# Moving statistics, routing, sums, projection pieces and the v copy to other slots of an attention loop

### Which function is being tuned?

```python
h = ssm_kernel(x, ...)                       # (8, 256, 512)
h = concatenate([h, txt], axis=1)            # (8, 384, 512)
h = h + attention(layernorm(h))              # 16 query heads, 4 key/value heads, head size 32, rotary
h = h + moe(layernorm(h))

# attention, per sequence
scores = einsum('bhqd,bhkd->bhqk', q, k) * HD ** -0.5
out = einsum('bhqk,bhkd->bhqd', softmax(scores), v)      # then @ Wo.T

# moe: softmax over 64 logits, top 6, at most 64 tokens per expert (in token order)
logits = x @ gate_w.T
topk_w, topk_i = top_k(softmax(logits), 6)
pos = place of the token in its expert's queue;  valid = pos < 64
y = down(silu(gate(x)) * up(x)), summed over the 6 experts with weights topk_w * valid
return y + (silu(x @ sw_gate) * (x @ sw_up)) @ sw_down
```

### What does the change do?

Only the attention phase is changed; no arithmetic is added or removed. What moves is this:

- Values of a group: the products with ones (the sums) now come first and those with v after them, six steps over four slots (2, 2, 1, 1) instead of three slots; v has three buffers instead of two.
- VectorE's divide is split: the transposes and the reciprocal of the sums run at the third slot of a group (`invert_sums`), the product at the first slot of the next group.
- The copy of v (ScalarE) stands ahead of the slot's exponential.
- Statistics of the next sequence: slot 4 instead of 6. Routing: slots 4, 5 and 6 instead of 5, 6, 9 and 10. TensorE's places product: slot 6 instead of 8. GpSimd's places: slot 7 instead of 10.
- The twelve pieces of the output projection: slots 9 to 15 instead of 9 to 14; the residual sums at slots 11 and 14 and slot 0 of the next iteration. The split of the attention output (`DIVIDED`) moves by one or more slots.

```diff
--- before.py
+++ after.py
@@ -462,7 +462,7 @@
         qb = sb("at_qb", [P, NTILE, SEQ], BF16)
-        vv = sb("at_v", [P, 2, NT, NKV * HD])
+        vv = sb("at_v", [P, 3, NT, NKV * HD])
         QT = sb("at_QT", [QR, NH + NKV, SEQ], F32R)
@@ -505,7 +505,8 @@
         mrow_ready = sem("mrow_ready")
-        scores_ready, probs_ready, pv_done = sem("scores_ready"), sem("probs_ready"), sem("pv_done")
+        scores_ready, probs_ready = sem("scores_ready"), sem("probs_ready")
+        sums_done, pv_done = sem("sums_done"), sem("pv_done")
         divide_step, o_ready, ohi_ready, olo_ready = sem("divide_step"), sem("o_ready"), sem("ohi_ready"), sem("olo_ready")
@@ -527,10 +528,13 @@
         KV_SLOT = {2: 0, 3: 1, 5: 2}
-        OUT_FROM = 9
-        OUT_SLOT = {OUT_FROM + 1: 0, OUT_FROM + 3: 1, OUT_FROM + 5: 2}
+        OUT_FIRST = {9: 0, 10: 2, 12: 5, 13: 7, 14: 8, 15: 10}
+        OUT_SECOND = {9: 1, 10: 3, 11: 4, 12: 6, 14: 9, 15: 11}
+        RESIDUAL_SLOT = {11: 0, 14: 1}
+        VALUE_STEPS = {0: (0, 1), 1: (2, 3), 2: (4,), 3: (5,)}
         TURN_SLOT = {2: (0, 1), 3: (2, 3)}
-        DIVIDED = {0: (-2,), 4: (-1,), NH - 1: (0, 1)}
+        DIVIDED = {0: (-4, -3), 1: (-2,), 5: (-1,)}
+        DIVIDE_STEPS = 3
         STACK = 16 * (2 * 6 + P // HD)
@@ -640,18 +644,22 @@
-                if not 0 <= G < NKV * B or q >= 2 * NT:
+                if not 0 <= G < NKV * B:
                     return
                 b, g = G // NKV, G % NKV
-                kt, sums = q % NT, q // NT
+                kt, sums = q % NT, 1 - q // NT
                 if q == 0:
                     pe.wait_ge(probs_ready, REP * (G + 1))
+                    wait(pe, divide_step, DIVIDE_STEPS * (G - 1) + 1 if G else 0)
+                if q == NT:
                     pe.wait_ge(v_copied, NT * (b + 1))
...
                 for j in range(REP):
-                    w = ones[:, :] if sums else vv[:, b % 2, kt, HD * g:HD * (g + 1)]
+                    w = ones[:, :] if sums else vv[:, b % 3, kt, HD * g:HD * (g + 1)]
                     m = T.matmul(ps[HD * j:HD * (j + 1), 3 + sums, 0:SEQ], w, PT[:, (REP * G + j) % RING, kt, :],
                                  start=(kt == 0), stop=(kt == NT - 1))
+                if q == NT - 1:
+                    m.then_inc(sums_done, 1)
                 if q == 2 * NT - 1:
@@ -695,6 +703,8 @@
                     pe.wait_ge(qlo_ready, NTILE * a + i - 2)
+                if i == 2:
+                    wait(pe, pos_read, a - 2)
                 for s in range(NT):
@@ -743,9 +753,8 @@
                 for n in range(NH):
-                    G, q = NKV * b + n // REP - 1, 2 * (n % REP)
+                    G, steps = NKV * b + n // REP - 1, VALUE_STEPS[n % REP]
                     units = range(PER_SLOT * (n - RAW_FROM), PER_SLOT * (n - RAW_FROM + 1)) if nxt and n >= RAW_FROM else ()
-                    pieces = range(2 * (n - OUT_FROM), 2 * (n - OUT_FROM + 1)) if prev and OUT_FROM <= n < OUT_FROM + 6 else ()
                     if main:
@@ -759,19 +768,21 @@
                         turn_heads(a, 2)
-                    values(G, q)
+                    for q in steps[0:1]:
+                        values(G, q)
+                    if prev2 and n == 4:
+                        logits(d)
+                    if prev2 and n == 6:
+                        places(d)
                     for u in units[2:4]:
                         raw(a, u)
-                    if prev2 and n == 8:
-                        places(d)
-                    for i in pieces[0:1]:
-                        project_out(c, i)
+                    if prev and n in OUT_FIRST:
+                        project_out(c, OUT_FIRST[n])
                     if nxt and n == 0:
...
                         turn_x(a, 3)
-                    values(G, q + 1)
-                    if prev2 and n == 4:
-                        logits(d)
+                    for q in steps[1:2]:
+                        values(G, q)
                     if nxt and n in KV_SLOT:
@@ -783,8 +794,8 @@
                         raw(a, u)
-                    for i in pieces[1:2]:
-                        project_out(c, i)
+                    if prev and n in OUT_SECOND:
+                        project_out(c, OUT_SECOND[n])
@@ -826,25 +837,25 @@
                 for n in range(NH):
+                    if nxt and n - 1 in KV_SLOT:
+                        s = KV_SLOT[n - 1]
+                        act.wait_ge(kv_ready, NT * a + s + 1)
+                        act.wait_ge(rope_k, NT * a + s + 1)
+                        if s == 0:
+                            wait(act, pv_done, NKV * (a - 2))
+                        A.activation(vv[:, a % 3, s, :], ps[:, 6, P:2 * P], ACT.Copy).then_inc(v_copied, 1)
                     if main:
...
                             A.activation(xT[:, 0, k, :], ps[:, 5 + k % 2, 0:SEQ], ACT.Copy).then_inc(xhi_ready, 1)
-                    if prev2 and n == 5:
+                    if prev2 and n == 4:
                         act.wait_ge(logits_ready, d + 1)
...
                         x2_copied(d, TURN_SLOT[n][0])
-                    if nxt and n - 1 in KV_SLOT:
-                        s = KV_SLOT[n - 1]
-                        act.wait_ge(kv_ready, NT * a + s + 1)
-                        act.wait_ge(rope_k, NT * a + s + 1)
-                        if s == 0:
-                            wait(act, pv_done, NKV * (a - 1))
-                        A.activation(vv[:, a % 2, s, :], ps[:, 6, P:2 * P], ACT.Copy).then_inc(v_copied, 1)
                     if prev2 and n in TURN_SLOT:
@@ -860,7 +871,7 @@
                         bf16_heads(a, NTILE - 1)
-                    if prev2 and n == 6:
+                    if prev2 and n == 5:
                         act.wait_ge(gmax_ready, d + 1)
@@ -955,16 +966,21 @@
-            def divide(G):
+            def invert_sums(G):
...
                     return
-                dve.wait_ge(pv_done, G + 1)
+                dve.wait_ge(sums_done, G + 1)
                 wait(dve, o_ready, G)
...
                      divide_step)
+
+            def divide(G):
+                if not 0 <= G < NKV * B:
+                    return
+                dve.wait_ge(pv_done, G + 1)
                 wait(dve, olo_ready, G - NKV + 1)
@@ -986,7 +1002,7 @@
             def routing(d, n):
-                if n == 5:
+                if n == 4:
                     dve.wait_ge(lg_copied, d + 1)
@@ -996,7 +1012,7 @@
                     link(V.tensor_copy(mf[:], mi[:]), route_step)
-                if n == 6:
+                if n == 5:
                     for s in range(NT):
@@ -1008,13 +1024,13 @@
                     V.tensor_tensor(mask[:], mask[:], threes[:, :, 2], ALU.add).then_inc(mask_ready, 1)
-                if n == 10:
+                if n == 6:
                     dve.wait_ge(gexp_ready, NT * (d + 1))
...
                     ins.then_inc(score_rows, 1)
-                if n == 9:
+                if n == 6:
                     dve.wait_ge(pos_ready, d + 1)
@@ -1039,14 +1055,17 @@
                         row_maximum(a, u)
-                    if prev and n - 1 in OUT_SLOT:
-                        residual(c, OUT_SLOT[n - 1])
-                    if n % REP == REP - 1 and n < RAW_FROM:
-                        divide(NKV * b + n // REP - 1)
+                    if n % REP == 0:
+                        divide(NKV * b + n // REP - 2)
+                    if prev and n in RESIDUAL_SLOT:
+                        residual(c, RESIDUAL_SLOT[n])
+                    if nxt and a + 1 < B and n == 4:
+                        statistics(a + 1)
                     if nxt and n == 0:
...
                     if prev2 and n == 0:
+                        residual(d, NT - 1)
                         statistics2(d)
@@ -1057,14 +1076,12 @@
                             q_lo(a, i)
-                    if nxt and a + 1 < B and n == 6:
-                        statistics(a + 1)
                     if prev2:
...
                         row_maximum(a, u)
-                    if n % REP == REP - 1 and n >= RAW_FROM:
-                        divide(NKV * b + n // REP - 1)
+                    if n % REP == REP - 2:
+                        invert_sums(NKV * b + n // REP - 1)
                     for u in units[4:]:
@@ -1115,9 +1132,9 @@
                         rope_sum(a, KV_SLOT[n - 1])
-                    if nxt and a + 1 < B and n == 7:
+                    if nxt and a + 1 < B and n == 4:
                         inverse_deviation(a + 1)
-                    if prev2 and n == 10:
+                    if prev2 and n == 7:
                         places(d)
```

### Where does the old version spend its time?

How to read it: one execution, slowest core, us unless ns; L and a number is a source line. 1 busy time by engine, 2 the same in 40 slices (tenths; PEclk the granted TensorE clock), 3 DMA queues, 4 the chain that set the end, 5 groups by cost and what they waited for, 6 DMA issues and landing times. The chain is left out here.

```text
span 1619.6 us, 23852 instructions
## 1 busy us (share of the span) xinstructions
PE 1315.0 (81%) x9072; PEld 827.1 (51%) x9072; DVE 747.6 (46%) x1658; ACT 397.0 (25%) x660; POOL 424.8 (26%) x455
## 2 busy tenths in 40 slices
PE   3095788898888888899888501999999999999994
PEld 2095443535344444535344401667676666766662
DVE  7983557564666656565653213222222233222330
ACT  3111214334343333424243102111111111111110
POOL 3000100202115142342534762122222222222221
PEclk8598768999798888989799655999999999999997
DMA  3023221314241404223233406979797989889882
GB/s 102 0 56 83 56 57 38 77 38 115 60 96 52 115 29 103 72 59 96 60 96 100 149 23 171 322 264 315 259 332 241 312 267 323 268 289 289 254 246 33
DMA packets 131629, 239.54 MB, mean 148 GB/s; under 512 B 59976, under 2 KB 65880, under 8 KB 131544
## 3 DMA queue, kind: packets, MB, share of 16 engines
q1 hardware_dynamic: 116024, 214.16, 42.2%
q0 software_dynamic: 15520, 24.22, 7.4%
HBM read 175.66 MB, written 38.90 MB: 132 GB/s over the span
## 5 line engine op out<-in xcount | busy, mean ns | idle before, releaser
L947 DVE TENSOR_REDUCE at_maxes<-at_ps 128x1 f32<-128x384 f32 x384 | 195.8, 552 | 97.2 <-PE at_ps L665 93.7
L805 ACT ACTIVATE bulk<-at_ps 128x1152 f32<-128x1152 f32 x128 | 144.6, 1130 | 352.0 <-PE at_ps L637 350.8
L1329 PE MATMUL mo_ps<-mo_x2s,mo_sgu 128*117 128x384 f32 (+1 forms) x1152 | 220.9, 344 | 0.0
L1329 PEld LDWEIGHTS mo_ps<-mo_x2s,mo_sgu 128*117 128x117 f32 (+1 forms) x1152 | 198.6, 181 | 13.3 <-issue 13.1
L1550 POOL DMA_INDIRECT out_rows<-mo_y,mo_scatter_ix x64 | 91.3, 1427 | 405.2 <-DMA out_rows<-mo_y,mo_scatter_ix 198.3
L1130 POOL DMA_INDIRECT slot_table<-at_toki,at_si x144 | 141.5, 982 | 50.4 <-issue 46.5
L665 PE MATMUL at_ps<-at_qb 32*128 32x384 bf16 x384 | 105.9, 384 | 32.1 <-DVE at_maxes L947 18.9
L628 PE MATMUL at_ps<-WxT,at_xT 128*128 128x512 f32 (+1 forms) x576 | 114.2, 351 | 11.4 <-ACT at_v L847 9.6
L1093 POOL TENSOR_TENSOR at_oTs<-at_oT,at_oTs 128x384 fp32r<-128x384 f32 x32 | 31.9, 1010 | 300.4 <-ACT at_oTs L821 300.4
L628 PEld LDWEIGHTS at_ps<-WxT,at_xT 128*128 128x128 f32 x576 | 90.2, 193 | 39.3 <-issue 25.0
L1343 PE MATMUL mo_ps<-mo_sd,mo_hs 117*128 117x512 f32 (+1 forms) x432 | 105.5, 398 | 3.6 <-DVE mo_so L1492 3.6
(11 more groups left out here) (198 smaller groups left out, 1653.9 us busy)
## 6 DMA issues: line engine op xcount, KB each, us to landing
mo_wgu<-in_L_ffn_w_gate SPq DMA_DIRECT2D x32, 704.0 KB
mo_wgu<-in_L_ffn_w_up SPq DMA_DIRECT2D x32, 704.0 KB
bulk<-in_L_ffn_w_gate SPq DMA_DIRECT2D x32, 704.0 KB, 7.2
bulk<-in_L_ffn_w_up SPq DMA_DIRECT2D x32, 704.0 KB, 8.5
mo_wd<-in_L_ffn_w_down SPq DMA_DIRECT2D x32, 512.0 KB
bulk<-in_L_ffn_w_down SPq DMA_DIRECT2D x32, 512.0 KB, 5.3
at_QT<-at_qhi SPq DMA_DIRECT2D x64, 192.0 KB
rows_scores<-at_x SPq DMA_DIRECT2D x8, 864.0 KB, 3.9
```

What stands on the lines that cost most here:

```text
L805: A.activation(PT[:, N % RING, :, :], ps[:, 0:NT, 0:SEQ], ACT.Exp, scale=float(HD) ** -0.5)\
L947: V.tensor_reduce(maxes[:, half, s, h:h + 1], ps[:, 5 + u % 2, 0:SEQ], AX.X, ALU.max, negate=True)\
L1329: m = M.matmul(ps[0:SW[c], 5 + g, 0:SEQ], sgu[:, wa, g, k, SO[c]:SO[c] + SW[c]], x2s[:, xa, k, :], start=(k3 == 0), stop=(k3 == 3 * KC - 1))
```

### How fast was the old version?

| | before |
|---|---|
| time, median of 3 | 1626.85 us (1623.62 to 1636.61) |
| time of the profiled execution | 1621.48 us |
| its span | 1619.6 us |
| mean granted TensorE clock | 0.874 |
| TensorE matmuls busy | 1315.0 us, 81% |
| VectorE busy | 747.6 us, 46% |
| ScalarE busy | 397.0 us, 25% |
| GpSimd busy | 424.8 us, 26% |

### Did it help?

The edit saved 1.6% of the run time.

| | before | after |
|---|---|---|
| time, median of 10 executions each | 1625.8 us (1619.01 to 1636.61) | 1601.18 us (1596.79 to 1603.38) |
| ratio, 95% interval | | 0.9843 (0.9820 to 0.9865) |
| time of the profiled execution | 1621.48 us | 1602.41 us |
| its span | 1619.6 us | 1600.7 us |
| mean granted TensorE clock | 0.874 | 0.882 |

The ratio of 0.9843 is 25 us. The two profiled executions are 18.9 us of span apart, a little less, and what follows divides those.

What follows compares the result with a forecast made beforehand. TensorE, busy about 80 of each 92 us iteration, was taken to set the loop's length, GpSimd's scatters the phase's end. Sum: 1627 - 38 - 20 + 23 = 1592 us, taken as 1596 us, range 1568 to 1622 us.

Steps and rivals of the forecast that it cites:

- TensorE's wait at slot 7 for the lower part of the split heads (at_qlo): Attention loop, slot 7: of 3.7 us an iteration 1 us stays, 2.7 us saved, as VectorE's work ahead moves or is split.
- The wait for the last row maxima at slot 0: Attention loop, slot 0: the 1.8 us wait goes, 1.6 us saved an iteration, as no divide stands between the maxima.
- The wait for ScalarE's copy of v: Attention loop: TensorE's 1.4 us wait an iteration for at_v goes, since the copy moves ahead of the exponential.
- The third residual in slot 0: Attention loop, slot 0: the residual moved there puts the second norm about 1 us later an iteration.
- Idle time in all: Attention loop: the wait terms sum to 5.4 us less an iteration, about seven times that with the first iterations, 38 us.
- The waits for the row maxima within an iteration: Attention loop, source line L665: of 2.2 us an iteration perhaps 0.7 us goes.
- The clock: TensorE's clock drops to 0.57 and 0.62 in an iteration; staying up gives 7 us, counted as 3 us, 20 us in all.
- The tail: Behind the last batch: scatters wait for GpSimd's places step in two iterations, nine each, so the last ends 23 us later.
- new waits: Allowance for moved work bringing new waits: 1596 us taken instead of the summed 1592 us.

### Why the prediction came out in its range, and which terms were off

The kernel went from 1626 to 1601 us (ratio 0.9843); 1596 us had been forecast, in a range of 1568 to 1622. Main cause of the gain: VectorE's divide no longer stands whole in front of work that TensorE waits for. Splitting it, with the sums multiplied ahead of the values and spread over four slots, takes 32 us (by the medians) to 34 us (by the ratio, 0.9791) off the kernel when it is the only thing changed; that it is the divide, and not the new places of the values, is read from the waits that went and not from a run of its own. Moving statistics and routing alone takes 10 to 11.5 us (0.9929). Against this stands a longer tail: with only GpSimd's step that turns places into slots put back, the changed kernel took 1582 us, so the new place of that step costs 19 to 21 us.

- **TensorE's wait at slot 7 for the lower part of the split heads (at_qlo), which VectorE computes (forecast: 2.7 us less an iteration).** Right: 24.2 us over the seven iterations became 4.6 us, 2.8 us each. Both parts are needed for it: either alone on the old kernel left 14.0 or 16.1 us.
- **The wait for the last row maxima at slot 0 (forecast: 1.6 us less).** Right in itself, 10.8 us became none; the next pair of transposes then waits for VectorE's part of the transposed input (at_xT) instead, 5.0 us against 1.4.
- **The wait for ScalarE's copy of v (at_v; forecast: goes, 1.4 us less). This step failed.** It went, 9.6 to 0.2 us, but the copy now stands ahead of the exponential and waits for VectorE's rope, and the scores wait for that exponential: 1.4 us in all before, 9.5 after. One wait was exchanged for another. With the copy put back behind the exponential the changed kernel was even 8 to 10 us faster (1592.96 us).
- **The third residual in slot 0 (forecast: puts the second norm 1 us later).** TensorE's wait for the second norm (x2) grew by the amount forecast, from 1.9 to 9.7 us up to the tail, but only about half of it can be the residual's. With pieces and residuals put back it was still 5.0 us, and with the values and the divide moved alone, all residuals in their old slots, 6.1 us. The price of pieces and residuals together is nearer twice the 7 us forecast: without their move the changed kernel took 1589.24 us, 12 us less by the medians and 15 us by the ratios.
- **Idle time in all (forecast: 5.4 us an iteration, 38 us).** Measured: 4.0 us less in each of four full iterations, and 28 us in all (85.1 to 57.0 us). The missing 10 us are about what the v copy was credited with; a new wait for the routing mask, 3.7 us, had not been forecast either. The waits for the row maxima within an iteration fell by 8.0 us instead of the 5 us forecast (18.9 to 10.9 us).
- **The clock (forecast: 3 us an iteration, 20 us).** In the four full iterations it gave more than that, 4.4 us of busy time each. In the five full iterations the mean clock was 0.83 to 0.88 before, and 0.94 to 0.98 after in four and 0.91 in the fifth. What failed is the step from one iteration to seven alike: the first iteration with scores went the other way, 0.84 to 0.68, and gave back 8 us, so that only 12 us were left. Its clock was 0.84 with only values and divide moved, 0.85 with only statistics and routing moved, and 0.68 to 0.78 in the changed kernel and the four that put one of its moves back.
- **The tail (forecast: 23 us longer).** It is 25.0 us longer in the profiled execution, but the sum is right in part by luck. The reason given, GpSimd's places step ahead of all scatters of a batch, makes some 18 of the 25 us: with that step alone put back the tail fell from 124.0 to 105.7 us. Of these, 13.6 us are in the last round, where GpSimd's idle wait ahead of the step is 19.6 us instead of 5.05, and 4.8 us in the round before; 11.5 us had been forecast for each. The other 7 us had no term in the forecast: ScalarE's copy of a last part of the attention output now stands behind its copy of the logits, and GpSimd, which needs it ahead of its scatters, comes to them later. With values and divide alone the tail grew by 2.7 us, with statistics and routing alone by 7.1 us, each time by as much as that step of GpSimd was later. The Trainium skill, "DMA: Bandwidth & Descriptors", section "SWDGE vs HWDGE vs iDMA", says that a GpSimd core computes the descriptors of the DMAs that GpSimd issues; the traces fit this, with GpSimd busy for 0.97 us with each scatter and 1.28 us from start to start.

The terms of the forecast summed to 35 us less, and 31 us less was taken as the number; the medians give 25 us. In the two profiled executions the measured terms come to 28 + 12 - 25 = 15 us, and 3.8 us outside the loop and the tail make it 18.9 us. So idle time and clock together were 18 us too large, and that the number lies within 5 us of the median is partly luck: 4 us had been taken off for new waits, and the medians are 6 us further apart than the profiled executions.

The two parts measured alone add up to 2.8% and the changed kernel with GpSimd's step put back gains 2.87%. That is not proof of plain addition, because this kernel also holds the v copy and the moved pieces, which cost 0.6 and 0.9% when they are taken from the change one at a time.

What stays open: why the clock is higher with the v copy behind the exponential; why it is lower in the first iteration with scores; which of pieces and residuals costs the 12 to 15 us; and which part of the step with values and divide gives its gain. That ScalarE's copy makes the last 7 us of the tail is read from the traces of four kernels; no run moved it alone. The change with all three costly moves put back together was not tried.

### What carries over to other kernels?

When a step is moved in one engine's list, read what stands behind it on that engine in the prologue and in the last rounds as well: GpSimd's places step cost nothing in the full iterations and some 20 us at the end, where no other work fills the time, and a copy of ScalarE that came to stand behind that of the logits cost another 7 us there. An order that lets ready work run ahead of a step that waits is the better one. Split a chain whose first half is ready early (sums, reciprocal) from the half that must wait, so that only the short half stands before urgent work. A wait that is taken away counts only if nothing behind the moved step now waits in its place: follow the engine that does the move, not just the one that waited.

### What did the runs show of the hardware?

The granted clock of the same work is not the same in each kernel. Iteration 0 holds the same instructions in the change and in the kernel with GpSimd's places step put back, as that step begins only two iterations later. The change, then the other:

```profile
218.87:294.22 75.35, 68.57 (x340) 33.51 (x339) 42.79 (x97) 26.41 (x36) 5.70 (x5) 0.68 0.20 42
```

```profile
219.62:292.08 72.46, 64.73 (x341) 32.87 (x340) 42.83 (x97) 26.41 (x36) 5.68 (x5) 0.76 0.21 44
```

The clock was 0.68 in one and 0.76 in the other, and the stretch 2.9 us shorter. In the change it stood at 0.50 (the level of 1.2 GHz) from 259 to 289 us, with TensorE busy for 9.1 to 9.4 of every 10 us:

```profile
259.00:269.00 10.00, 9.14 (x40) 2.76 (x32) 6.74 (x14) 2.26 (x2) 0.00 (x0) 0.50 0.12 26
```

So a stretch without long waits can stay at the lower level, and a comparison of two kernels by one profile each carries some 3 us of this. The Trainium skill, "TensorE: Matmul & The Clock Gate", Part 1 "The HAM clock gate", tells of a gate with two levels, half rate and full, and says that the number of cold matmuls of the same kernel varies from run to run; the stretches at 0.50 above and at 1.00 (229 to 249 us of the change) agree with the two levels, and four executions of the kernel with GpSimd's places step put back, granted 0.886 to 0.907 in the mean, with the variation.

A small step of VectorE took several times its own length where its new slot brought it beside one of GpSimd. The three products that make the score rows take 0.25 us each at the median, before and after; the longest is 0.60 us before and 1.61 us after (count, then ns least, median and most; before it was 248/252/597). After, and then the place in the timelines of VectorE and GpSimd:

```profile
L1031 DVE TENSOR_SCALAR at_x<-at_es,at_rsum x24: 240/250/1611, 404.5 to 904.9; 128x64 f32<-128x64 f32 x24
```

```profile
566.56 1.94 DVE L1031 TENSOR_SCALAR at_x<-at_es,at_rsum 128x64 f32<-128x64 f32 x3
...
566.58 1.53 POOL L1106 TENSOR_TENSOR at_r<-at_r 128x640 f32<-128x640 f32 x1 [2.57 <-DVE at_r L943]
```

The three, 1.94 us together, last until just behind GpSimd's rope sum (566.58 to 568.11 us), and three other full iterations show the same 1.93 or 1.94 us. Behind them stand the place step, on which the transposes of slot 7 now wait, and the split sums. The Trainium skill, "SBUF — State Buffer", section "Terms", tells of a port pair for which VectorE and GpSimd lock each other out for a whole instruction; the trace agrees with it here (1.61 us against 0.25), though no run took the rope sum away. How much of the change's time hangs on it is open.
